# Attention in groups of four units with half-width projections, in a four-stage token tower

**Profile.** The page is one execution under the profiler, slowest core; times in us unless marked ns, Lnnn a source line. Parts: engine busy times, 40 slices in busy tenths (PEclk is TensorE's granted clock), DMA queues, the critical chain, the costliest instruction groups (busy, mean ns, idle before and its releaser), DMA issues. The chain is left out here.

```text
span 2902.7 us, 38922 instructions
## 1 busy us (share of the span) xinstructions
PE 2451.0 (84%) x16199; PEld 1008.4 (35%) x16199; DVE 871.6 (30%) x1616; ACT 1546.7 (53%) x2151; POOL 96.3 (3%) x111
## 2 busy tenths in 40 slices
PE   4634847477489799999999999999999999999766
PEld 3423746466322323333323323323323323333222
DVE  5486768676635601000100000000000000000264
ACT  3548575854243455555555555555555555555422
POOL 5300000000000000000000000000000000000010
PEclk9766668677679899999999999999999999999978
DMA  4212111111000000000000000000000000000001
GB/s 48 30 40 59 31 30 31 30 31 59 18 0 8 6 1 1 1 1 1 1 1 1 1 1 1 1 1 1 1 1 1 1 1 1 1 1 1 4 0 29
DMA packets 57296, 34.39 MB, mean 12 GB/s; under 512 B 20734, under 2 KB 55270, under 8 KB 56870
## 3 DMA queue, kind: packets, MB, share of 16 engines
q1 hardware_dynamic: 54054, 26.98, 3.4%
q0 software_dynamic: 3072, 4.98, 1.5%
HBM read 27.50 MB, written 4.46 MB: 11 GB/s over the span
## 5 line engine op out<-in xcount | busy, mean ns | idle before, releaser
L1774 ACT ACTIVATE sigmoid_attention_sig<-sigmoid_attention_ps_s 128x1024 f32<-128x1024 f32 x1024 | 992.6, 1021 | 766.0 <-PE sigmoid_attention_ps_s L1724 766.0
L1737 PE MATMUL sigmoid_attention_acc<-sigmoid_attention_sig,sigmoid_attention_v 128*64 128x512 f32 x4096 | 991.6, 605 | 0.0
L1737 PEld LDWEIGHTS sigmoid_attention_acc<-sigmoid_attention_sig,sigmoid_attention_v 128*64 128x64 f32 x4096 | 248.3, 136 | 504.6 <-issue 342.2
L1724 PE MATMUL sigmoid_attention_ps_s<-sigmoid_attention_y_hi,sigmoid_attention_x_hi 64*128 64x512 f16 x2048 | 393.9, 381 | 0.6 <-ACT sigmoid_attention_sig L1774 0.5
L1724 PE MATMUL sigmoid_attention_ps_s<-sigmoid_attention_y_hi,sigmoid_attention_x_lo 64*128 64x512 f16 x2048 | 388.4, 376 | 0.0
L1724 PE MATMUL sigmoid_attention_ps_s<-sigmoid_attention_y_lo,sigmoid_attention_x_hi 64*128 64x512 f16 x2048 | 388.4, 376 | 0.0
L1783 DVE TENSOR_SCALAR sigmoid_attention_y_hi<-sigmoid_attention_ps_p 128x512 f16<-128x512 f32 x64 | 44.3, 692 | 743.6 <-PE sigmoid_attention_ps_p L1699 743.6
L1724 PEld LDWEIGHTS sigmoid_attention_ps_s<-sigmoid_attention_y_hi,sigmoid_attention_x_hi 64*128 64x128 f16 x2048 | 99.0, 93 | 476.3 <-ACT sigmoid_attention_sig L1774 313.1
L1790 DVE TENSOR_SCALAR sigmoid_attention_v<-sigmoid_attention_ps_p 128x512 f32<-128x512 f32 x64 | 43.6, 691 | 523.7 <-PE sigmoid_attention_ps_p L1705 522.9
L1724 PEld LDWEIGHTS sigmoid_attention_ps_s<-sigmoid_attention_y_hi,sigmoid_attention_x_lo 64*128 64x128 f16 x2048 | 99.7, 94 | 121.2
L1052 PE MATMUL state_space_layers_ps_s<-state_space_layers_u,tate_space_layers_turned 128*64 128x64 f32 x1024 | 49.3, 281 | 104.3 <-DVE state_space_layers_u L934 68.7
(11 more groups left out here) (399 smaller groups left out, 2297.0 us busy)
## 6 DMA issues: line engine op xcount, KB each, us to landing
state_space_layers_toep<-kernel_rows SPq DMA_DIRECT2D x32, 512.0 KB, 4.8
parked_resid<-all_resid SPq DMA_DIRECT2D x1, 2048.0 KB, 6.7
state_space_layers_u<-parked_resid SPq DMA_DIRECT2D x1, 2048.0 KB, 7.8
out_h<-end_turned SPq DMA_DIRECT2D x8, 256.0 KB, 3.1
embed_tokens_rows<-in_rows,embed_tokens_index POOLq DMA_INDIRECT x64, 3.5
state_space_layers_w_in<-in_L_attn_Wout SPq DMA_DIRECT2D x8, 32.0 KB, 4.0
tate_space_layers_b_left<-in_L_attn_bout SPq DMA_DIRECT2D x1, 256.0 KB, 4.8
kernel_rows<-state_space_layers_krow SPq DMA_DIRECT2D x16, 7.9 KB, 1.7
```

What stands on the lines that cost most here:

```text
L1724: last = nc.tensor.matmul(ps_s[u % 2][:, h, :], xs[rows, t * P:(t + 1) * P], ys[rows, n % 2, :], start=part == 0, stop=part == 2)
L1737: last = nc.tensor.matmul(acc[blk % 2][h * D:(h + 1) * D, :], v[:, b % 2, j, 2 * hp + h, :], sig[:, u % RING, h, :], start=j == 0 and hp = ...
L1774: nc.scalar.activation(sig[:, u % RING, :, :], ps_s[u % 2][:, :, :], ACT.Sigmoid, scale=SCALE / (X_UP * Y_UP)).then_inc(sig_ok, 1)
```

**Starting point.**

| what | value |
|---|---|
| median of 3 runs | 2896.95 us (2895.93 to 2903.39) |
| the profiled execution | 2904.41 us, span 2902.7 us |
| TensorE (PE) busy | 2451.0 us, 84% of the span |
| ScalarE (ACT) busy | 1546.7 us, 53% |
| VectorE (DVE) busy | 871.6 us, 30% |
| value products, L1737, 4096 instructions | 991.6 us busy, 605 ns each |
| score products, L1724, 3 x 2048 instructions | 393.9, 388.4 and 388.4 us busy |
| sigmoids, L1774, 1024 instructions | 992.6 us busy, 766.0 us idle before them |

**Reference program.**

```python
def _L1_attn_ref(q_input, Wq, Wk, Wv, Wo):
    b, s, f = q_input.shape          # 4, 2048, 64
    h = Wq.shape[1] // f             # 8
    q = (q_input.reshape(b * s, f) @ Wq).reshape(b, s, f, h)
    k = (q_input.reshape(b * s, f) @ Wk).reshape(b, s, f, h)
    v = (q_input.reshape(b * s, f) @ Wv).reshape(b, s, f, h)
    attn = jax.nn.sigmoid(jnp.einsum('bifh,bjfh->bijh', q, k) * SCALE)
    wv = jnp.einsum('bijh,bjfh->bifh', attn, v).reshape(b * s, f * h)
    return jax.nn.relu(wv @ Wo).reshape(b, s, f)
...
    h = h + _L1_attn_ref(_layernorm(h, axis=-1), Wq, Wk, Wv, Wo)
```

**Patch.** TensorE takes four units' scores and then the values of the same four units, in place of two units' scores and the values of the two before. There are three score slots of two banks in place of two, and to make room the accumulator and the projection bank exist once in place of twice. A y projection, a value projection and the turning of a block are each written as pairs of products that fill 64 output rows each, in place of one product of 128. The sixteen value tiles of the first batch go through the six banks of the score slots, and VectorE and ScalarE read every other one.

```diff
-    RING = 4
+    GROUP, SLOTS, RING = 4, 3, 4
-    ps_s = [m.ps(f"ps_s{i}", [P, 2, BLK]) for i in range(2)]
-    acc = [m.ps(f"acc{i}", [P, BLK]) for i in range(2)]
-    ps_p = [m.ps(f"ps_p{i}", [P, BLK]) for i in range(2)]
+    ps_s = [m.ps(f"ps_s{i}", [P, 2, BLK]) for i in range(SLOTS)]
+    acc = m.ps("acc", [P, BLK])
+    ps_p = m.ps("ps_p", [P, BLK])
+    FIRST = 2 * SLOTS
+    def first_bank(c):
+        return ps_s[c % FIRST // 2][:, c % 2, :]
-    GROUPS = CHUNKS // 2
-    Y_AT, END_AT, V_AT = 1, 3, 5
+    GROUPS = CHUNKS // GROUP
+    Y_AT, END_AT, V_AT = 1, 2, 3
...
             def project_y(n):
-                lhsT = w_y[:, 2 * hp:2 * hp + 2, :].rearrange("p a f -> p (a f)")
-                nc.tensor.matmul(dst[:, :], lhsT, x_hi[:, cols], start=True, stop=False)
-                nc.tensor.matmul(dst[:, :], lhsT, x_lo[:, cols], start=False, stop=True).then_inc(p_mm, 1)
+                for x_part in (x_hi, x_lo):
+                    for h in range(2):
+                        last = nc.tensor.matmul(dst[h * D:(h + 1) * D, :], w_y[:, 2 * hp + h, :], x_part[:, cols],
+                                                start=x_part is x_hi, stop=x_part is x_lo)
+                last.then_inc(p_mm, 1)
+            def first_v(c):
+                if c >= FIRST:
+                    pe.wait_ge(v0_read[c % 2], (c - FIRST) // 2 + 1)
+                rhs = w_v[:, :, :].rearrange("p a f -> p (a f)")
+                nc.tensor.matmul(first_bank(c), x_hi[:, c * P:(c + 1) * P], rhs, start=True, stop=False)
+                nc.tensor.matmul(first_bank(c), x_lo[:, c * P:(c + 1) * P], rhs, start=False, stop=True).then_inc(v0_mm, 1)
             def project_v(t):
-                nc.tensor.matmul(dst[:, :], x_hi[:, t * P:(t + 1) * P], rhs, start=True, stop=False)
-                nc.tensor.matmul(dst[:, :], x_lo[:, t * P:(t + 1) * P], rhs, start=False, stop=True).then_inc(p_mm, 1)
+                for x_part in (x_hi, x_lo):
+                    for h in range(2):
+                        tokens = slice(t * P + h * D, t * P + (h + 1) * D)
+                        last = nc.tensor.matmul(dst[h * D:(h + 1) * D, :], x_part[:, tokens], rhs,
+                                                start=x_part is x_hi, stop=x_part is x_lo)
+                last.then_inc(p_mm, 1)
             def turn_out(blk):
                 for i in range(BLK // P):
-                    last = nc.tensor.matmul(dst[:, i * D:(i + 1) * D], accS[:, blk % 2, i * P:(i + 1) * P], eye2[:, :], start=True, stop=True)
+                    for h in range(2):
+                        tokens = slice(i * P + h * D, i * P + (h + 1) * D)
+                        last = nc.tensor.matmul(dst[h * D:(h + 1) * D, i * D:(i + 1) * D], accS[:, blk % 2, tokens], eye2[:, :],
+                                                start=True, stop=True)
             def scores(u):
-                if u >= 2:
-                    pe.wait_ge(sig_ok, u - 1)
+                if u == 0:
+                    for reader in v0_read:
+                        pe.wait_ge(reader, CHUNKS // 2)
+                if u >= SLOTS:
+                    pe.wait_ge(sig_ok, u - SLOTS + 1)
             def mix(u):
-                if j == 0 and hp == 0 and blk >= 2:
-                    pe.wait_ge(o_read, blk - 1)
+                if j == 0 and hp == 0 and blk >= 1:
+                    pe.wait_ge(o_read, blk)
...
-                    u = n * CHUNKS + 2 * g
-                    scores(u)
-                    scores(u + 1)
+                    u = n * CHUNKS + GROUP * g
+                    for i in range(GROUP):
+                        scores(u + i)
...
-                    if u >= 2:
-                        mix(u - 2)
-                        mix(u - 1)
-            mix(UNITS - 2)
-            mix(UNITS - 1)
+                    for i in range(GROUP):
+                        mix(u + i)
...
         def _(act):
+            for c in range(1, CHUNKS, 2):
+                act.wait_ge(v0_mm, c + 1)
+                nc.scalar.activation(v[:, 0, c, :, :].rearrange("p h f -> p (h f)"), first_bank(c), ACT.Copy,
+                                     scale=1.0 / (X_UP * M_UP)).then_inc(v0_read[1], 1)
         def _(dve):
-            for c in range(CHUNKS):
-                take_v(c)
-                job += 1
+            for c in range(0, CHUNKS, 2):
+                dve.wait_ge(v0_mm, c + 1)
+                nc.vector.tensor_scalar(v[:, 0, c, :, :].rearrange("p h f -> p (h f)"), first_bank(c),
+                                        1.0 / (X_UP * M_UP), None, ALU.mult).then_inc(v0_read[0], 1)
```

More of the change, by code:

```diff
@@ L1660, in sigmoid_attention @@
     accS = m.sb("accS", [P, 2, BLK])
-    ps_s = [m.ps(f"ps_s{i}", [P, 2, BLK]) for i in range(2)]
-    acc = [m.ps(f"acc{i}", [P, BLK]) for i in range(2)]
-    ps_p = [m.ps(f"ps_p{i}", [P, BLK]) for i in range(2)]
+    ps_s = [m.ps(f"ps_s{i}", [P, 2, BLK]) for i in range(SLOTS)]
+    acc = m.ps("acc", [P, BLK])
+    ps_p = m.ps("ps_p", [P, BLK])
     qk_mm, sig_ok, pv_mm, p_mm, p_read, o_read = map(m.sem, ("qk_mm", "sig_ok", "pv_mm", "p_mm", "p_read", "o_read"))
+    v0_mm, v0_read = m.sem("v0_mm"), [m.sem(f"v0_read_{engine}") for engine in ("dve", "act")]
+    FIRST = 2 * SLOTS
+    def first_bank(c):
+        return ps_s[c % FIRST // 2][:, c % 2, :]
     BLOCKS = BATCH * QB
@@ L1667, in sigmoid_attention @@
     UNITS = SPANS * CHUNKS
-    GROUPS = CHUNKS // 2
-    Y_AT, END_AT, V_AT = 1, 3, 5
-    y_done, v_done, jobs = {0: 1}, {c: c + 2 for c in range(CHUNKS)}, CHUNKS + 1
+    GROUPS = CHUNKS // GROUP
+    Y_AT, END_AT, V_AT = 1, 2, 3
+    y_done, v_done, jobs = {0: 1}, {}, 1
     for n in range(SPANS):
@@ L1688, in bank @@
             def bank():
-                if job >= 2:
-                    pe.wait_ge(p_read, job - 1)
-                return ps_p[job % 2]
+                if job >= 1:
+                    pe.wait_ge(p_read, job)
+                return ps_p
             def project_y(n):
@@ L1723, in scores @@
                         rows = slice(h * D, (h + 1) * D)
-                        last = nc.tensor.matmul(ps_s[u % 2][:, h, :], xs[rows, t * P:(t + 1) * P], ys[rows, n % 2, :],
+                        last = nc.tensor.matmul(ps_s[u % SLOTS][:, h, :], xs[rows, t * P:(t + 1) * P], ys[rows, n % 2, :],
                                                 start=part == 0, stop=part == 2)
@@ L1731, in mix @@
                 pe.wait_ge(sig_ok, u + 1)
-                if n % (QB * PAIRS) == 0:
+                if n % (QB * PAIRS) == 0 and b >= 1:
                     pe.wait_ge(p_read, v_done[b * CHUNKS + j])
-                if j == 0 and hp == 0 and blk >= 2:
-                    pe.wait_ge(o_read, blk - 1)
+                if j == 0 and hp == 0 and blk >= 1:
+                    pe.wait_ge(o_read, blk)
                 for h in range(2):
-                    last = nc.tensor.matmul(acc[blk % 2][h * D:(h + 1) * D, :], v[:, b % 2, j, 2 * hp + h, :], sig[:, u % RING, h, :],
+                    last = nc.tensor.matmul(acc[h * D:(h + 1) * D, :], v[:, b % 2, j, 2 * hp + h, :], sig[:, u % RING, h, :],
                                             start=j == 0 and hp == 0, stop=j == CHUNKS - 1 and hp == PAIRS - 1)
@@ L1743, in _ @@
             for c in range(CHUNKS):
-                project_v(c)
-                job += 1
+                first_v(c)
             for n in range(SPANS):
                 for g in range(GROUPS):
-                    u = n * CHUNKS + 2 * g
-                    scores(u)
-                    scores(u + 1)
+                    u = n * CHUNKS + GROUP * g
+                    for i in range(GROUP):
+                        scores(u + i)
                     if g == Y_AT and n + 1 < SPANS:
@@ L1773, in _ @@
                     act.wait_ge(pv_mm, u - RING + 1)
-                nc.scalar.activation(sig[:, u % RING, :, :], ps_s[u % 2][:, :, :], ACT.Sigmoid,
+                nc.scalar.activation(sig[:, u % RING, :, :], ps_s[u % SLOTS][:, :, :], ACT.Sigmoid,
                                      scale=SCALE / (X_UP * Y_UP)).then_inc(sig_ok, 1)
@@ L1782, in split_y @@
                 dve.wait_ge(p_mm, job + 1)
-                nc.vector.tensor_scalar(y_hi[:, n % 2, :], ps_p[job % 2][:, :], Y_UP / (X_UP * M_UP), None, ALU.mult)
+                nc.vector.tensor_scalar(y_hi[:, n % 2, :], ps_p[:, :], Y_UP / (X_UP * M_UP), None, ALU.mult)
                 dve.drain()
-                nc.vector.scalar_tensor_tensor(y_lo[:, n % 2, :], ps_p[job % 2][:, :], Y_UP / (X_UP * M_UP), y_hi[:, n % 2, :],
+                nc.vector.scalar_tensor_tensor(y_lo[:, n % 2, :], ps_p[:, :], Y_UP / (X_UP * M_UP), y_hi[:, n % 2, :],
                                                ALU.mult, ALU.subtract).then_inc(p_read, 1)
@@ L1789, in take_v @@
                 dve.wait_ge(p_mm, job + 1)
-                nc.vector.tensor_scalar(v[:, t // CHUNKS % 2, t % CHUNKS, :, :].rearrange("p h f -> p (h f)"), ps_p[job % 2][:, :],
```

(12 more changed lines are left out.)

**Estimate beforehand.** It took TensorE, never resting in the attention stage, as the bound, with time lost at shape changes. Savings of 80 us less a wait of up to 13, say 75, gave 2821 us, range 2800 to 2856 us.

**After the run.** New time over old: 0.968, so faster.

The changed kernel takes 2808.34 us (median of 4 runs, 2803.67 to 2809.54) against 2900.17 us for the kernel before on the same chips (4 runs, 2895.93 to 2905.38): a ratio of 0.968, 95% interval 0.9657 to 0.9702, 92 us less. The forecast was 2821 us.

What follows compares the result with a forecast made beforehand.

Steps and rivals of the forecast that it cites:

- 256 rounds fewer: Attention stage: groups of four make 256 rounds of 512, each saving about 0.25 us lost at two shape changes, 64 us.
- 111 projections in the loop at half width: Attention loop: projections in the value products' shape should pay no shape change of their own, 0.10 us less each, 11 us.
- first value tiles read by two engines, through six banks: At the start: VectorE reads sixteen value tiles at 0.69 us each; half going to ScalarE saves 5 us.
- wait of the fourth unit's scores for its slot: Each group's fourth score needs the first sigmoid: no wait, or about 0.05 us on 256 groups, up to 13 us lost.
- halves that run one after the other: Projections: if their halves ran in sequence, this would cost 48 us and the kernel would end at 2870 us.
- way to a slower kernel: Three score slots make each group wait 0.45 us for sigmoids: 115 us against 80 saved, 2932 us; slower given 0.05.

**Why the prediction was right, and which of its terms were off.**

The main cause of the measured outcome is the number of times that TensorE changes between score products of 64 rows by 128 columns and value products of 128 rows by 64. Every round, the scores of a group of units and then values, costs about 0.256 us for two such changes, and groups of four halve the rounds from 512 to 256: 65.5 of the 94.6 us by which the attention stage got shorter. With groups of two again (and their values two units behind), but the third score slot and the half-width products kept, the kernel took 2875.6 us in place of 2808.3 us; with groups of one the stage grew by another 131.6 us for 512 more rounds, 0.257 us each.

The parts of the stage's gain, each from its own comparison:

| part | forecast, us | measured, us |
|---|---|---|
| 256 rounds fewer | 64 | 65.5 |
| 111 projections in the loop at half width | 11 | about 15 |
| 15 turnings at half width | not priced | about 8 |
| first value tiles read by two engines, through six banks | 5 | 4 |
| wait of the fourth unit's scores for its slot | about 5 lost in the sum, up to 13 | 0 |
| sum | 75 | 93, of 94.6 |

- The forecast took the gain from the starts in the timeline: a round of 3.27 us holds 3.01 us of streaming, and the rest is paid at the changes of shape. That step held, and so did its size. The rest was not a wait for ScalarE: a third score slot, with groups of two, left the round at 3.27 us. What the profile names as having ended a wait is misleading here. Before the change it puts the 0.81 us of idle time of the weight load ahead of the scores down to a sigmoid, which had ended 0.46 us earlier; after the change the same load sits idle for the same 0.81 us, and no sigmoid is named.
- What a change of shape costs can be seen in the weight loads. Between products of one shape the next weights are loaded while the product before still streams. Across a change the load starts together with its product, 0.31 us after the start of the last half-precision product, where 0.215 us is the usual distance. The late load is not by itself the price: within the scores of the changed kernel a load that came only 0.02 us before its product (2004.59 and 2004.61 us) cost nothing, whereas across a change the load itself starts 0.10 us late. Nor is it a new bank or a wait in the program: from the projection to the values behind it both change too, and the starts lie 0.21 us apart. Moving the projections behind the values showed that the number type plays no part in the 0.10 us: float32 values to a half-precision projection of the same shape had no gap, the projection to scores had it. The Trainium skill, "TensorEngine Tiling (Array Packing)", section Key Properties, says that changing the tiling mode, not just the tile, drains TensorE. The traces agree as far as they go: every change of shape between these products shows the gap, at about 0.10 us; the drain itself is not seen in them. The round's other 0.05 us goes with the first float32 weights of the values, for where these are loaded ahead, behind a half-width projection, the values take 3.53 us in place of 3.58 us.
- The projections were forecast to save one gap of 0.10 us each by taking the shape of the value products; they save 0.14 us. Put back to full width they took 0.54 us of a round, at half width 0.40 us (6.68 less 6.28 us), because the float32 value weights behind them, of the same shape, are now also loaded ahead (at 2011.87 us, with the projection's last product): the values behind a projection took 3.53 us in place of 3.58 us. The forecast's price for halves that run one after the other, 48 us, was not paid, for they ran side by side.
- The turning of a finished block was left out of the forecast's sum without a reason. At full width its time is that of eight float32 weight loads, 0.97 of 1.03 us; at half width, with the same columns streamed, it takes 0.51 us. With projections and turnings at full width the kernel took 2831.75 us, 23.4 us more.
- The fourth unit's scores go into the slot of the first and need its sigmoid to be done; the forecast gave this up to 0.05 us per group. Their weight load was indeed late, by 0.2 us (2004.59 us, where the product before started at 2004.39), but it still came 0.02 us before the usual start of its product, and both this product and the next started on time. How much hangs on the slot, groups of four with two slots show: each group waits 0.9 us more and the kernel took 3036.75 us. The forecast's way to a slower kernel, score slots that hold TensorE to ScalarE's pace, was thus a sound mechanism, and the third slot is what averts it.

So the path and the main term were right, and not by luck, since no large error hid another. What was mis-sized comes beside the rounds: the halves at 23 us in place of 11, and a wait at 0 where the sum held about 5. These make the 17 us by which the forecast sum of 75 us fell short of the median change of 92 us. About 2 us of the stage's 94.6 us stay unexplained.

**What to carry to other kernels.**

Where TensorE shows no idle time, compare the starts of its products with the streaming of each, and look for a constant excess where the shape in the array changes; then put products of one shape behind one another, as many as the buffers allow, and give small jobs between them the shape of a neighbour. Price the group by its buffers first: here the third slot let groups of four gain 67 us over groups of two, and with two slots groups of four took about 137 us longer than the kernel before. Do not take the engine that a profile names before such a gap for its cause before you have compared its end with the gap. For products with few moving columns, count the weight loads instead: in the turning of a block at full width they filled 0.97 of 1.03 us.

**What the runs showed of the hardware.**

- A change between products of 64 rows by 128 columns and of 128 by 64 costs about 0.10 us beyond streaming each way, and so does one between either and a full-width product: with the projections at full width, 0.31 us from start to start on either side, where 0.215 us is streaming. A whole round trip with float32 values cost 0.256 us at 256 against 512 rounds, and 0.257 us at 512 against 1024.
- Two half-width products side by side stream in the time of one: a projection in halves took 0.24 and 0.21 us from pair to pair, a full-width product 0.23 us.
- Between products of one shape, a weight load that came 0.2 us late for want of a sigmoid, 0.02 us before its product, cost nothing.
- Eight full-width float32 weight loads with 64 streamed columns each took 0.97 us, about 0.12 us a load; the turning of a block that they set took 1.03 us, and 0.51 us in half-width pairs.
